# The last softmax attention in two passes with an added mask, and the spreading of the query over strips on ScalarE

### What is the reference?

```python
def _L3_xattn_ref(query, key_in, value, src_mask, pad_mask, Wq, bq, Wk, bk, Wv, bv, Wo, bo):
    q = _split_heads(query @ Wq.T + bq)
    k = _split_heads(key_in @ Wk.T + bk)
    v = _split_heads(value @ Wv.T + bv)
    scores = jnp.einsum('bhqd,bhkd->bhqk', q, k) / jnp.sqrt(jnp.float32(D_K))
    pm = pad_mask[:, None, None, :]
    scores = jnp.where(pm == 0, jnp.float32(-1000000000.0), scores)
    scores = scores + src_mask
    p_attn = jax.nn.softmax(scores, axis=-1)
    x = jnp.einsum('bhqk,bhkd->bhqd', p_attn, v)
    ...
    return x @ Wo.T + bo
...
x = x + jnp.tanh(g_xattn[3]) * _L3_xattn_ref(_layernorm(x, axis=-1), ctx_1024, ctx_1024, mask_1x1xSxS2_ff0, mask_BxS2_ik0, ...)
```

### Which lines change?

Layer 3 now calls `two_pass_attention` too, with the added mask and its transpose (`src`); `softmax_attention` and its constants go. For the first half of S, TensorE puts the mask into the bank by two products with the identity, and the scores are accumulated on it. For the second half of S and for both halves of ST, VectorE adds the mask in place in PSUM, 128 x 1024 elements at a time; the largest and the exponential wait for that. In all three softmax attentions, `spread_q` moves from VectorE (two instructions) to ScalarE (four instructions a batch), between `keep_x` and the second exponential.

```diff
-def two_pass_attention(nc, sem, core, w, masked, later):
+def two_pass_attention(nc, sem, core, w, masked, src, later):
 
     ctx_in, later_in = [sem("ctx_in0"), sem("ctx_in1")], sem("later_in")
     zeroed, scaled, prepared, bvb_ready, bo_mixed, bo_part, bo_ready = sem("zeroed"), sem("scaled"), sem("prepared"), sem("bvb_ready"), sem("bo_mixed"), sem("bo_part"), sem("bo_ready")
+    strips = sem("strips")
     xn_ready, xT_ready, xnT_out = sem("xn_ready"), sem("xT_ready"), sem("xnT_out")
     kv_ready, k_out, v_out, k_on, kz_out = sem("kv_ready"), sem("k_out"), sem("v_out"), sem("k_on"), sem("kz_out")
     q_ready, q_out, m_ready, qz_out = sem("q_ready"), sem("q_out"), sem("m_ready"), sem("qz_out")
     s_ready, top, st_ready, expd = sem("s_ready"), sem("top"), sem("st_ready"), sem("expd")
+    st_added, s_added = sem("st_added"), sem("s_added")
     av_ready, recip, o_out, y_ready = sem("av_ready"), sem("recip"), sem("o_out"), sem("y_ready")
     x_biased, x_new, stats_new = sem("x_biased"), sem("x_new"), sem("stats_new")
     B = core.two
@@ -479,6 +161,9 @@
                 nc.vector.tensor_scalar(w.bk[:], w.bk[:], B.aug[:, 0:1], None, ALU.add).then_inc(scaled, 1)
                 nc.vector.tensor_scalar(w.wq[:], w.wq[:], float(HD) ** -0.5, None, ALU.mult).then_inc(prepared, 1)
                 nc.vector.tensor_scalar(w.bq[:], w.bq[:], float(HD) ** -0.5, B.aug[:, 1:2] if masked else 0.0, ALU.mult, ALU.add).then_inc(prepared, 1)
+                dve.wait_ge(prepared, 2)
+                for x in range(2):
+                    nc.vector.tensor_scalar(B.bq_of[:, 2 * x:2 * x + 2], w.bq[:], core.even16[:, x:x + 1], None, ALU.mult).then_inc(strips, 1)
                 if masked:
                     dve.wait_ge(scaled, 1)
                     nc.vector.scalar_tensor_tensor(out=w.bk[:], in0=B.aug[:, 1:2].to_broadcast([P, 2]), scalar=-NEG, in1=w.bk[:],
@@ -498,24 +183,24 @@
                 wait(dve, y_ready, n)
                 nc.vector.tensor_tensor(core.oT[:], O[:, 0:128], B.recip[:], ALU.mult).then_inc(o_out, 1)
 
+            def add_src(n):
+                wait(dve, s_ready, n * 2 + 2)
+                nc.vector.tensor_tensor(S[:].rearrange("p (h k) -> p h k", k=P), S[:].rearrange("p (h k) -> p h k", k=P),
+                                        src[0][:].rearrange("p (o k) -> p o k", o=1).to_broadcast([P, 8, P]), ALU.add).then_inc(s_added, 1)
+
             def largest(n, pair):
+                if src is not None and pair:
+                    wait(dve, s_added, n + 1)
                 wait(dve, s_ready, n * 2 + pair + 1)
                 wait(dve, m_ready, n - 1)
                 to = B.top[n % 2][:].rearrange("p (h g s c) -> p g h s c", h=2, g=GROUPS, c=16)[:, 2 * pair:2 * pair + 2, :, :, HD]
                 nc.vector.tensor_reduce(out=to, in_=S[:].rearrange("p (g h s k) -> p g h s k", g=2, h=2, k=P), op=ALU.max, axis=AX,
                                         negate=True).then_inc(top, 1)
 
-            def spread_q(n):
-                if n == 0:
-                    dve.wait_ge(prepared, 2)
-                wait(dve, m_ready, n + 1)
-                wait(dve, st_ready, 2 * (n - 1))
-                for f in range(2):
-                    last = nc.vector.scalar_tensor_tensor(out=half(B.qz[n % 2], f, 256).rearrange("p (s k) -> p s k", k=P),
-                                                          in0=half(QT[n % 2], f, P).rearrange("p (o k) -> p o k", o=1).to_broadcast([P, 2, P]),
-                                                          scalar=w.bq[:, f:f + 1], in1=B.own[:].rearrange("p (s k) -> p s k", k=P),
-                                                          op0=ALU.add, op1=ALU.mult)
-                last.then_inc(qz_out, 1)
+            def add_src_turned(n, pair):
+                wait(dve, st_ready, n * 2 + (1 - pair) + 1)
+                nc.vector.tensor_tensor(ST[:].rearrange("p (h k) -> p h k", k=P), ST[:].rearrange("p (h k) -> p h k", k=P),
+                                        src[1][:].rearrange("p (o k) -> p o k", o=1).to_broadcast([P, 8, P]), ALU.add).then_inc(st_added, 1)
 
             def add_x(n):
                 wait(dve, y_ready, n + 1)
@@ -531,12 +216,17 @@
             for b in STEPS:
                 if there(b - 4):
                     divide(b - 4)
+                if src is not None and there(b - 2):
+                    add_src_turned(b - 2, 1)
                 if there(b):
                     largest(b, 0)
-                if there(b - 1):
-                    spread_q(b - 1)
                 if there(b - 4):
                     add_x(b - 4)
+                if src is not None:
+                    if there(b):
+                        add_src(b)
+                    if there(b - 2):
+                        add_src_turned(b - 2, 0)
                 if there(b):
                     largest(b, 1)
                 if there(b + 3):
@@ -584,7 +274,7 @@
         @block.scalar
         def _(act):
             def exponentials(n, pair):
-                wait(act, st_ready, n * 2 + (1 - pair) + 1)
+                wait(act, st_ready if src is None else st_added, n * 2 + (1 - pair) + 1)
                 wait(act, av_ready, n - 1)
                 nc.scalar.activation(B.probsT[n % 2][:, pair * 1024:(pair + 1) * 1024], ST[:], ACT.Exp).then_inc(expd, 1)
 
@@ -618,6 +308,17 @@
                     last = nc.scalar.activation(half(B.qT[n % 2], f, P), half(QT[n % 2], f, P), ACT.Identity, bias=w.bq[:, f:f + 1])
                 last.then_inc(q_out, 1)
 
+            def spread_q(n):
+                if n == 0:
+                    act.wait_ge(strips, 2)
+                wait(act, m_ready, n + 1)
+                wait(act, st_ready, 2 * (n - 1))
+                for f in range(2):
+                    for x in range(2):
+                        last = nc.scalar.activation(half(B.qz[n % 2], 2 * f + x, P), half(QT[n % 2], f, P), ACT.Identity,
+                                                    bias=B.bq_of[:, 2 * x + f:2 * x + f + 1], scale=core.even16[:, x:x + 1])
+                last.then_inc(qz_out, 1)
+
             for b in STEPS:
                 if there(b - 2):
                     exponentials(b - 2, 1)
@@ -625,6 +326,8 @@
                     keep_k_v(b + 1)
                 if there(b + 2):
                     keep_x(b + 2)
+                if there(b - 1):
+                    spread_q(b - 1)
                 if there(b - 2):
                     exponentials(b - 2, 0)
                 if there(b + 1):
@@ -642,12 +345,17 @@
                     if pair == 0:
                         wait(pe, qz_out, st + 1)
                     wait(pe, expd, st * 2 + pair)
+                with_src = src is not None and pair == 0
+                if with_src and there(n):
+                    for g in range(2):
+                        nc.tensor.matmul(S[:, g * 512:(g + 1) * 512], core.ident[:], src[0][:].rearrange("p (o k) -> p o k", o=1).to_broadcast([P, PER, P]),
+                                         start=True, stop=True, skip_group_check=True)
                 for f in range(2):
                     for g in range(2):
                         if there(n):
                             r = rows(2 * pair + g)
                             last = nc.tensor.matmul(S[:, g * 512 + f * 256:g * 512 + f * 256 + 256], half(B.qT[n % 2], f, P)[r, :],
-                                                    half(B.kz[n % 2], f, 256)[r, :], start=True, stop=True)
+                                                    half(B.kz[n % 2], f, 256)[r, :], start=not with_src, stop=True, skip_group_check=True)
                             if (f, g) == (1, 1):
                                 last.then_inc(s_ready, 1)
                     for g in range(2):
```

More of the change, by code:

```diff
@@ L19 @@
 PER = HEADS // GROUPS
-SIDE = HEADS // 2
-VW = 96
 E = 8
@@ L69, in wait @@
     eng.wait_ge(sem, value)
[L72 to L81, removed]
 def exists(b):
     return not isinstance(b.n, int) or 0 <= b.n < NB
[L88 to L102, removed]
 def tile_of(t, n, w=D):
@@ L148, in _ @@
                 sp.sem_clear(s)
[L151 to L279, removed]
-                if exists(b.shift(-2)):
-                    add_to_x(b.shift(-2))
-                if not exists(b) and exists(b.shift(-1)):
-                    norm_o(b.shift(-1))
-                if exists(b):
-                    softmax(b, 1, lambda: norm_x(b.shift(3)) if exists(b.shift(3)) else None)
-            norm_x(Batch(0, 0))
-            pipelined(dve, step)
-            dve.wait_ge(x_new, NB)
-            nc.vector.bn_stats(tile_of(core.stats, NB - 1, 6), tile_of(core.x, NB - 1)).then_inc(stats_new, 1)
-            dve.wait_ge(stats_new, NB)
-        @block.gpsimd
-        def _(pool):
-            def spread(b):
-                wait(pool, k_plain, b.n + 1)
-                wait(pool, scores, b.n * 2 - 2)
-                nc.gpsimd.tensor_tensor(core.kz[b.slot][:].rearrange("p (s k) -> p s k", k=P),
```

(191 more changed lines are left out.)

12 lines of the change are left out of this document (1 added, 11 removed).

### Where does the old version spend its time?

One profiled execution on the slowest core, in us unless ns is written; L12 is line 12 of the kernel. 1 busy time (PEld: TensorE's weight loads), 2 busy tenths in 40 slices (PEclk: granted clock), 3 DMA queues, 4 the chain that ended last, 5 costly groups with the idle time before them and its releaser, 6 DMA issues. The chain is left out here.

```text
span 1895.8 us, 39888 instructions
## 1 busy us (share of the span) xinstructions
PE 1382.7 (73%) x12952; PEld 1073.0 (57%) x12953; DVE 1088.0 (57%) x2538; ACT 741.8 (39%) x1579; POOL 574.1 (30%) x717
## 2 busy tenths in 40 slices
PE   4995984929997166440854999950893799999978
PEld 3784764626776156340533888750572577677756
DVE  5784765313443656450336888751335789898942
ACT  2552433415554144220432555420451344454443
POOL 3221210753333058506432333206231111111100
PEclk9997995969999589755985999965896799999989
DMA  5129101111111500001223000011113000000001
GB/s 181 32 47 169 33 3 45 49 52 46 54 54 37 161 17 12 1 24 54 65 79 121 13 12 14 7 45 43 47 54 102 23 8 6 7 7 6 4 6 39
DMA packets 100725, 84.33 MB, mean 44 GB/s; under 512 B 10992, under 2 KB 94064, under 8 KB 99312
## 3 DMA queue, kind: packets, MB, share of 16 engines
q1 hardware_dynamic: 91632, 64.12, 13.3%
q0 software_dynamic: 8960, 18.43, 3.0%
HBM read 51.97 MB, written 30.55 MB: 44 GB/s over the span
## 5 line engine op out<-in xcount | busy, mean ns | idle before, releaser
L1401 DVE TENSOR_TENSOR big<-bankS,key_on 128x512 f32<-128x512 f32 (+1 forms) x152 | 94.4, 621 | 268.3 <-PE bankS L1442 257.4
L1381 POOL DMA_INDIRECT outputs<-big,places x152 | 146.7, 965 | 246.7 <-DVE big L1409 123.2
L589 ACT ACTIVATE big<-bankS 128x1024 f32<-128x1024 f32 x128 | 131.1, 1024 | 186.2 <-PE bankS L656 186.2
L505 DVE TENSOR_REDUCE xnT<-bankS 128x8 f32<-128x1024 f32 x128 | 156.3, 1221 | 35.9 <-PE bankS L649 35.8
L1442 PE MATMUL bankS<-w_big,big 128*128 x304 | 153.2, 587 | 19.5 <-ACT big L1420 10.7
L649 PE MATMUL bankS<-kz,two 32*128 32x256 f32 x1024 | 155.6, 423 | 9.7 <-ACT two L618 5.1
L1437 PE MATMUL bankT<-ident,big 128*128 128x128 f32 x152 | 42.6, 284 | 154.2 <-DMA big<-rows_in 154.2
L656 PE MATMUL bankS<-two 32*128 32x256 f32 x1024 | 148.3, 407 | 1.1 <-ACT big L589 1.1
L1424 ACT ACTIVATE big<-bankS 128x512 f32<-128x512 f32 (+1 forms) x152 | 82.3, 541 | 159.7 <-PE bankS L1447 157.9
L408 PE MATMUL bankO<-v,big 128*128 128x96 f32 x1024 | 135.8, 282 | 9.1 <-ACT big L351 9.1
L1304 POOL DMA_INDIRECT rows_in<-key_neg,slots x128 | 124.4, 972 | 39.6 <-issue 37.8
(11 more groups left out here) (295 smaller groups left out, 3366.9 us busy)
## 6 DMA issues: line engine op xcount, KB each, us to landing
big<-rows_in SPq DMA_DIRECT2D x38, 258.0 KB, 2.8
big<-outputs SPq DMA_DIRECT2D x16, 512.0 KB, 4.1
rows_in<-key_neg SPq DMA_DIRECT2D x5, 1548.0 KB, 22.6
ctxT<-in_ctxT SPq DMA_DIRECT2D x96, 64.0 KB, 1.8
w_big<-in_w SPq DMA_DIRECT2D x2, 2304.0 KB, 10.8
key_on<-in_b SPq DMA_DIRECT2D x2, 2048.0 KB, 6.8
w_big<-in_w SPq DMA_DIRECT2D x2, 2048.0 KB, 10.2
outputs<-big,places POOLq DMA_INDIRECT x152
```

What stands on the lines that cost most here:

```text
L505: nc.vector.tensor_reduce(out=to, in_=S[:].rearrange("p (g h s k) -> p g h s k", g=2, h=2, k=P), op=ALU.max, axis=AX, negate=True).then_in ...
L589: nc.scalar.activation(B.probsT[n % 2][:, pair * 1024:(pair + 1) * 1024], ST[:], ACT.Exp).then_inc(expd, 1)
L1381: nc.gpsimd.indirect_dma_start(core.outputs, bass.IndirectOffsetOnAxis(ap=core.places[:, t:t + 1], axis=0), X.y[:, t % 8 * D:(t % 8 + 1) * ...
L1401: nc.vector.tensor_tensor(X.h[t.slot][:, 0:H], S[t.slot][:, 0:H], core.b1_big[:, bass.ds(e * H, H)], ALU.add).then_inc(biased, 1)
```

### How long did it take before?

| what | before |
|---|---|
| time, median of three | 1906.18 us |
| the profiled execution: its own time, its span | 1897.5 us, 1895.8 us |
| TensorE busy, share of the span | 1382.7 us, 73% |
| VectorE busy | 1088.0 us, 57% |
| ScalarE busy | 741.8 us, 39% |
| layer 2's attention: first normalisation starts, last statistics start | 1013.9 us, 1241.1 us |
| layer 3's attention: first normalisation starts, last statistics start | 1472.5 us, 1814.4 us |

### What was predicted before the run?

The prediction took TensorE and VectorE taking turns on single S and ST buffers to bound layer 3: 17 us over 32 batches, plus about 12 for filling and draining, less 1; 1906 + 28 = 1934 us. It predicted 1930, range 1890 to 1958.

### Did it help?

Change in run time: +4.6%.

The changed kernel took 1988.1 us (median of four runs, 1986.28 to 1994.87), against 1903.37 us for the kernel before in the same rounds: a ratio of 1.0455, 95% interval 1.0414 to 1.0495. It is slower, as forecast, but by 85 us and not by 24 (1930 against 1906.18; 28 by the forecast's own sum), and outside the range of 1890 to 1958.

A forecast was written before the change was run, and what follows sets the result against it.

The forecast's parts named there:

- the forecast's own sum: Whole kernel: 1906 us plus 28 us gives 1934 us, from layer 3's batches, filling and draining, and set-up.
- Layers 0 and 2 were to stay as they are within 3 us: Attention of layers 0 and 2: moving the spreading from VectorE to ScalarE brings no change, within 3 us.
- The four new instructions: Spreading of the query on ScalarE: some 1.3 us a batch, fitting into its idle half.
- neither TensorE nor VectorE was to be full: Layer 3: each has 8.0 us of work, but turns on single S and ST buffers make about 10.7 us a batch.
- the mask's products: Layer 3's loop on TensorE: two products of 512 columns, 1.7 us a batch.
- the 0.3 us allowed for handoffs: Layer 3's loop: the steps make 10.4 us a batch, with handoffs about 10.7.
- The forecast's way to the other side: Layer 3: overlapping turns give 9.2 us a batch, gain 31, lose 12, about 1887 us; faster by over 0.5%: 0.17.
- Layer 3's cost: Layer 3's batches go from 10.18 to about 10.7 us, costing 17 us over 32 batches, besides filling and draining.
- filling and draining the pipeline: Layer 3: the pipeline runs four steps behind rather than two, adding about 12 us.
- The shorter set-up: Set-up of the kernel: it gives back 1 us.

### Why was the prediction right in its direction and wrong in its size?

The main cause of the 85 us was not forecast: about half of it, 46.3 us by the stages of the trace (19.9 in layer 0, 26.4 in layer 2), comes from moving the spreading of the query, the copy of it into strips for the second pass, to ScalarE, in two attentions where apart from two small multiplications at set-up nothing else changed. TensorE's product for the next query overwrites the PSUM bank from which the spreading reads, and so waits for it. The instruction that waited for the spreading (L318) in the trace of the changed kernel, with us and times:

```profile
  PE bankT L389: 80.7, 86
```

Of these 80.7 us, 22.3 fall in layer 0 and 25.3 in layer 2, 47.6 together beside the 46.3 that the two stages grew by; before, the product never waited for the spreading there. Layer 0's stage itself varied by up to 11 us between runs with the spreading on VectorE (249.9 to 261.3 us), so its 19.9 us is the less certain of the two. With the spreading back on VectorE alone the kernel took 1935.75 us, and with the spreading left on ScalarE and only the query's product moved into the middle of the product of probabilities and values it took 1931.65, against 1988.1. The other half, 42.9 us, is layer 3's stage, and nearly all of it is the two passes with the mask in both: with the spreading on VectorE 38.8 us were left, so the 33.1 us that TensorE waited for the spreading there were worth only some 4.

The direction was not luck: with the spreading back on VectorE, layer 3's two passes alone still make the kernel slower, 1935.75 us, a ratio of 1.022 (interval 1.0172 to 1.0267). That this time lies next to the 1934 us of the forecast's sum is partly luck, as layer 3 cost 38.8 us rather than 29, while layer 0's stage came out 10 us shorter than in the kernel before.

Point by point:

- Layers 0 and 2 were to stay as they are within 3 us, as ScalarE's four new instructions would fit into its idle half and TensorE was full: this step failed, by 46.3 us. The room was there: with the query's product moved, ScalarE did the same work, 75% busy, and TensorE was full again at 6.46 us a batch. But room on an engine says nothing of when it finishes. Before, VectorE ended the spreading 0.31 us ahead of TensorE's need; on ScalarE it stood behind an exponential and four copies, ended 1.08 us later against TensorE's second half of scores, and TensorE idled 0.84 us a batch. The wait for the spreading (`qz_out` in `queries`) stood in the code before, without cost, and the forecast did not price it.
- The four new instructions were put at some 1.3 us a batch: they took 1.53 us, 0.49 us each, where ScalarE's copy of the query with a bias takes 0.366. Against the 0.88 us on VectorE the length accounts for 0.65 us of the 1.08 us and the later start for 0.43.
- In layer 3 neither TensorE nor VectorE was to be full, because they take turns on one buffer of S and one of ST, at about 10.7 us a batch: right. The batch took 10.75 us, with TensorE busy 79% and VectorE 70%. Of the terms, the mask's products took 1.91 us rather than 1.7, which the 0.3 us allowed for handoffs made up for. With the spreading on VectorE the batch took 10.74 us, and leaving out the mask's products as well brought it to 8.84, so their 1.91 us lay on the loop; with the mask left out altogether layer 3 took 231.9 us with TensorE full. The forecast's way to the other side, in which the turns overlap and a batch takes 9.2 us, did not come about.
- Layer 3's cost was put at 17 us over 32 batches and 12 us for filling and draining the pipeline: mis-sized, 29 us where 42.9 were measured. The first statistics of layer 3 came 62.6 us after the first normalisation (1516.8 to 1579.4) where they had come after 42.3 (1472.5 to 1514.8), so filling alone cost 20.3 us; the mean granted clock in it was 0.81 against 0.78 before, so a lower clock was not the reason. The stretch behind it grew from 299.6 to 322.2 us, by 22.6. The filling follows the batch, as the pipeline runs ahead by several steps and each waits its turn: in layer 3, with the spreading on VectorE, it took 63.6 us at 10.74 us a batch, 52.1 at 8.84 without the mask's products, and 42.4 with no mask.
- The shorter set-up was to give back 1 us: the first normalisation started at 19.1 in place of 20.1 us. Right.

That S and ST cannot simply have a second buffer is a matter of space: the kernel's PSUM tensors hold 512 + 2 x 1024 + 2 x 512 + 512 = 4096 fp32 values a partition. The Trainium skill, in "PSUM — Partial Sum Buffer", section "Specifications (TRN2)", counts eight banks of 512 such values, which these fill; no run here tried another division of the banks.

What stays open: in layer 3, ScalarE's exponential and copy of the next query (the mask in both passes, spreading on ScalarE) ended at 1723.02 us, some 0.4 us after VectorE's largest (1721.36 + 1.22). TensorE's `scores` waits for both before the mask's products, which by the code need neither; putting these products ahead of the waits was not tried. A second slot for the query was not tried either.

### What carries over to other kernels?

Before work is moved to an engine with room, list every wait that its completion releases, the waits for a buffer to come free too, and compare when the new engine ends it with when each waiter arrives: here a margin of 0.31 us turned into a wait of 0.84 us, and the batch went from 6.34 to 7.21 us. Where two engines pass a single buffer back and forth, add up the durations on the loop, not the busy shares: here 1.91 us of products on the loop were worth 1.90 us a batch although their engine was busy only 78%, while 0.88 us of spreading on VectorE, which fell into a wait, left the batch where it was. When a long wait cannot be shortened, other ready work of the waiting engine can be put ahead of it: here that alone brought the time from 1988.1 to 1931.65 us, the ratio to the kernel before from 1.0455 to 1.0192.

### What did the runs show of the hardware?

An ACTIVATE, the instruction of ScalarE, of 128x128 fp32 from PSUM took 0.366 us with a bias per partition (L308) and 0.49 us with bias and scale per partition (L318), yet four in a row took 1.53 us, 0.43 less than four times one, since they overlap. The Trainium skill, in "ScalarE: Activation LUTs", section "What ACT_TABLE_LOAD costs", states that each operand of that kind, one value per partition, adds about 93 ns; the trace has 124 ns between the two groups, and for these two forms that is the figure to use. VectorE's addition in place in PSUM, 128x1024 fp32, took 1228 ns, against 1215 ns for the addition from PSUM to SBUF in layer 3 of the kernel before.
